# One ring of six buffers for one-hot pieces, 104 of 192 pieces counted where they were searched, C rows issued ahead of pieces

### What is the reference?

```python
x1 = einsum('ij,bcj->bci', spiral_eye, x).transpose(0, 2, 1)   # one-hot (4096, 4096): a permutation
x2 = flip(x1, axis=1)
m1 = mamba(layernorm(x1), ...)                                 # and m2 of x2
    # mamba: in_proj, causal conv of 4 taps, silu, x_proj -> dt, B, C; softplus(dt)
    # h = h * exp(dt * A) + (dt * x) * B;  y = sum over 16 states of h * C   (a scan over 4096 tokens)
    # y = (y + x * D) * silu(z);  out_proj
out = conv_w @ concat(despiral_eye @ m1, despiral_r_eye @ m2) + conv_b
```

### What was edited?

The four search buffers and the two count buffers become one ring of six. Loaded pieces form one stream, sorted by the step that needs them. Of the tiles searched within the steps, all four pieces of tiles 32 to 47 are counted in the steps after their search, and the last two pieces of tiles 12 to 31 too; these 104 pieces are loaded once. The other 88 are loaded again, from step 91 on, and counted in the steps that are free. A buffer is filled again three steps after its piece's last use, in the order of the stream. In an iteration SyncE issues B rows, then C rows, then pieces; before, it was B rows, pieces, C rows.

```diff
-FIND_RING, COUNT_RING = PIECES, 2
+EYE_RING = 6
-EARLY_RING = FIND_RING + COUNT_RING + 10
+EARLY_RING = EYE_RING + 10
...
-COUNT_STEPS = [n * STEPS_PER_UNIT + s for n in range(UNITS) for s in range(STEPS_PER_UNIT)
-               if n >= GATHER_UNITS or s % 2 == 0][:NEYE * PIECES]
-COUNT_AT = {g: p for p, g in enumerate(COUNT_STEPS)}
-
-FIND_RELOAD, COUNT_RELOAD = 3, 3
...
+BUSY_TILES = EARLY_TILES + 4
+REREAD_FROM = FIND_AT[NT - 1] + 4
...
+        self.cell = PIECES * i + h
+        self.need = FIND_AT[i] if find else count_step
...
+def eye_stream():
+    pieces = []
+    for i in range(EARLY_TILES, NEYE):
+        for h in range(PIECES):
+            later = None
+            if i >= NT:
+                later = FIND_AT[i] + 1 + h
+            elif i >= BUSY_TILES and h >= 2:
+                later = FIND_AT[i] + (1 if h == 2 else 3)
+            pieces.append(Piece(i, h, True, later))
+    taken_steps = {p.count_step for p in pieces}
+    counted_cells = {p.cell for p in pieces if p.count_step is not None}
+    free = (g for g in range(REREAD_FROM, UNITS * STEPS_PER_UNIT) if g not in taken_steps)
+    for cell in range(NEYE * PIECES):
+        if cell not in counted_cells:
+            pieces.append(Piece(cell // PIECES, cell % PIECES, False, next(free)))
+    return sorted(pieces, key=lambda p: (p.need, p.i, p.h))
...
+RELOAD = 3
+
+
+def reload_steps():
+    at, last = {}, 0
+    for j in range(EYE_RING, len(STREAM)):
+        p = STREAM[j - EYE_RING]
+        last = max(last, (p.need if p.count_step is None else p.count_step) + RELOAD)
+        at.setdefault(last, []).append(j)
+    return at
...
+    def load_piece(queue, j):
+
+        slot, p = j % EYE_RING, STREAM[j]
+        if j < EYE_RING:
+            last = max(q for q in range(PIECES * EARLY_TILES) if q % EARLY_RING == slot)
+            queue.wait_ge(made, index["f", last // PIECES] + 1)
+        elif STREAM[j - EYE_RING].count_step is None:
+            queue.wait_ge(made, index["f", STREAM[j - EYE_RING].i] + 1)
         else:
...
+            queue.wait_ge(counted, COUNTED[j - EYE_RING])
+        queue.dma_start(lay.eye[slot].rearrange("p (b n) -> p b n", b=PIECE), eye_source(p.cell)).then_inc(eye_ld[slot], 16)
...
             load_b(g)
-            if not again:
-                for i in range(EARLY_TILES, NEYE - 1):
-                    if FIND_AT[i] + FIND_RELOAD == g:
-                        for h in range(PIECES):
-                            load_eye(sp, PIECES * (i + 1) + h)
-                p = COUNT_AT.get(g - COUNT_RELOAD)
-                if p is not None and p + COUNT_RING < NEYE * PIECES:
-                    load_count(sp, p + COUNT_RING)
             if g:
                 load_c(g - 1)
+            if not again:
+                for j in RELOAD_AT.get(g, ()):
+                    load_piece(sp, j)
...
-        def count(p):
-
-            act.wait_ge(count_ld[p % COUNT_RING], 16 * (p // COUNT_RING + 1))
-            nc.scalar.activation(lay.counts[p % COUNT_RING], lay.counts[p % COUNT_RING], ACT.Exp, scale=-3e38,
-                                 accum_out=lay.zeros[:, p:p + 1]).then_inc(counted, 1)
+        def count(j):
+
+            p, piece = STREAM[j], lay.eye[j % EYE_RING]
+            if p.find:
+                act.wait_ge(made, took("f", p.i))
+            act.wait_ge(eye_ld[j % EYE_RING], piece_loads(j))
+            nc.scalar.activation(piece, piece, ACT.Exp, scale=-3e38,
+                                 accum_out=lay.zeros[:, p.cell:p.cell + 1]).then_inc(counted, 1)
```

More of the change, by code:

```diff
@@ L111, in turns, with __init__ @@
-def turns(p):
-    return sum(slot_of(o) == slot_of(p) for o in range(p + 1))
+BUSY_TILES = EARLY_TILES + 4
+REREAD_FROM = FIND_AT[NT - 1] + 4
+class Piece:
+    def __init__(self, i, h, find, count_step):
+        self.i, self.h, self.find, self.count_step = i, h, find, count_step
+        self.cell = PIECES * i + h
[17 more added lines that the diff above has]
+    return sorted(pieces, key=lambda p: (p.need, p.i, p.h))
@@ new lines @@
+STREAM = eye_stream()
+COUNT_ORDER = sorted((j for j, p in enumerate(STREAM) if p.count_step is not None), key=lambda j: STREAM[j].count_step)
+COUNT_AT = {STREAM[j].count_step: j for j in COUNT_ORDER}
+SEARCHED = {p.cell: j for j, p in enumerate(STREAM) if p.find}
+COUNTED = {j: k + 1 for k, j in enumerate(COUNT_ORDER)}
+RELOAD = 3
[6 more added lines that the diff above has]
+    return at
@@ L116, in block_products, with early_turns @@
+RELOAD_AT = reload_steps()
+def early_turns(slot):
+    return sum(p % EARLY_RING == slot for p in range(PIECES * EARLY_TILES))
 def block_products(kind, n):
@@ L208, in __init__ @@
         self.cw_t = [folds.take(KD * DIM).rearrange("p (k n) -> p k n", k=KD) for _ in range(DIRS)]
-        self.eye_words = c.take((FIND_RING + COUNT_RING) * PIECE * P)
+        self.eye_words = c.take(EYE_RING * PIECE * P)
         hb_words = c.take(RING * KI * T)
@@ L213, in __init__ @@
         early = Carve(hb_words)
-        pieces = [self.eye_words[:, i * PIECE * P:(i + 1) * PIECE * P] for i in range(FIND_RING + COUNT_RING)]
-        self.eye = pieces + [early.take(PIECE * P) for _ in range(EARLY_RING - FIND_RING - COUNT_RING)]
-        self.counts = pieces[FIND_RING:]
+        pieces = [self.eye_words[:, i * PIECE * P:(i + 1) * PIECE * P] for i in range(EYE_RING)]
+        self.eye = pieces + [early.take(PIECE * P) for _ in range(EARLY_RING - EYE_RING)]
         self.x_tok = c.take(X_RING * DIM).rearrange("p (i n) -> p i n", i=X_RING)
@@ L402, in scan_phase @@
     eye_ld = [] if again else [sem(f"eye_ld{i}") for i in range(EARLY_RING)]
-    count_ld = [] if again else [sem(f"count_ld{i}") for i in range(COUNT_RING)]
     x_got = [] if again else [sem(f"x_got{i}") for i in range(X_RING)]
@@ L454, in eye_source, with load_early, piece_loads @@
         return t["despiral"][r, 2 * d + half][:, PIECE * h:PIECE * (h + 1), :]
[L456 to L465, removed]
-        else:
[L467 to L470, removed]
+    def load_early(queue, p):
+        slot = p % EARLY_RING
+        if p >= EARLY_RING:
+            queue.wait_ge(made, index["f", (p - EARLY_RING) // PIECES] + 1)
+        queue.dma_start(lay.eye[slot].rearrange("p (b n) -> p b n", b=PIECE), eye_source(p)).then_inc(eye_ld[slot], 16)
+    def load_piece(queue, j):
[5 more added lines that the diff above has]
+            queue.wait_ge(made, index["f", STREAM[j - EYE_RING].i] + 1)
+        else:
+            queue.wait_ge(counted, COUNTED[j - EYE_RING])
+        queue.dma_start(lay.eye[slot].rearrange("p (b n) -> p b n", b=PIECE), eye_source(p.cell)).then_inc(eye_ld[slot], 16)
+    def piece_loads(j):
+        return 16 * (early_turns(j % EYE_RING) + j // EYE_RING + 1)
     def sync_program(sp):
@@ L476, in sync_program @@
             for p in range(2 * PIECES):
-                load_eye(sp, p)
+                load_early(sp, p)
             sp.dma_start(lay.ident, t["ident"]).then_inc(ident_ld, 16)
@@ L482, in sync_program @@
             for p in range(2 * PIECES, 3 * PIECES):
-                load_eye(sp, p)
+                load_early(sp, p)
             weights.load_x(sp, t, 0)
             for p in range(3 * PIECES, 5 * PIECES):
-                load_eye(sp, p)
+                load_early(sp, p)
             weights.load_projections(sp, t, 0)
-            for p in range(5 * PIECES, (EARLY_TILES + 1) * PIECES):
-                load_eye(sp, p)
+            for p in range(5 * PIECES, EARLY_TILES * PIECES):
+                load_early(sp, p)
+            for j in range(PIECES):
+                load_piece(sp, j)
             weights.load_z(sp, t, 0)
@@ L493, in sync_program @@
                 sp.dma_start(lay.cw_t[d], t["conv_w"][d]).then_inc(fold_ld, 16)
-            for p in range(COUNT_RING):
-                load_count(sp, p)
+            for j in range(PIECES, EYE_RING):
+                load_piece(sp, j)
         else:
@@ L548, in make @@
                     p = PIECES * n + b // PIECE
+                    if n < EARLY_TILES:
+                        slot, loads = p % EARLY_RING, 16 * (p // EARLY_RING + 1)
+                    else:
+                        slot, loads = SEARCHED[p] % EYE_RING, piece_loads(SEARCHED[p])
                     if b == 0 and n == 0:
@@ L551, in make @@
                     if b % PIECE == 0:
-                        pe.wait_ge(eye_ld[slot_of(p)], 16 * turns(p))
+                        pe.wait_ge(eye_ld[slot], loads)
                     c = b % PIECE
-                    high = lay.eye[slot_of(p)][:, c * P:(c + 1) * P].bitcast(BF16)[:, 1::2]
+                    high = lay.eye[slot][:, c * P:(c + 1) * P].bitcast(BF16)[:, 1::2]
                     m = nc.tensor.matmul(bank[:, 0:2], high, lay.places_bf[:, b], start=(b == 0), stop=(b == NT - 1))
```

### Where does the old version spend its time?

How to read it: one execution, slowest core, us unless ns; L and a number is a source line. 1 busy time by engine, 2 the same in 40 slices (tenths; PEclk the granted TensorE clock), 3 DMA queues, 4 the chain that set the end, 5 groups by cost and what they waited for, 6 DMA issues and landing times. The chain is left out here.

```text
span 2075.7 us, 26751 instructions; the slowest of 8 cores (2049.2 to 2075.7 us)
## 1 busy us (share of the span) xinstructions
PE 1488.1 (72%) x8290; PEld 1010.0 (49%) x8290; DVE 1724.9 (83%) x1915; ACT 1523.6 (73%) x3302; POOL 1756.3 (85%) x706
## 2 busy tenths in 40 slices
PE   1666687767868676786877768777877767696672
PEld 1233555545555454555555545545555544555462
DVE  0068888989888998988999888979999988989992
ACT  3467677777777778787777869778787868787660
POOL 0078699888998989899998989989999989899993
PEclk9878797888978888897888889798888889799785
DMA  9769778788788878769888898879889899977442
GB/s 265 236 185 282 229 228 248 237 248 281 219 266 236 255 247 255 236 196 268 273 260 282 253 270 267 255 227 283 268 266 279 257 256 242 264 228 239 160 135 77
DMA packets 150543, 501.18 MB, mean 241 GB/s; under 512 B 20560, under 2 KB 30032, under 8 KB 150384
## 3 DMA queue, kind: packets, MB, share of 16 engines
q1 hardware_dynamic: 132240, 472.90, 76.0%
q10 hardware_dynamic: 14304, 20.06, 2.8%
q0 software_dynamic: 3840, 6.32, 1.2%
HBM read 484.53 MB, written 14.68 MB: 240 GB/s over the span
## 5 line engine op out<-in xcount | busy, mean ns | idle before, releaser
L1065 POOL TENSOR_TENSOR arena<-arena 128x2048 f32<-128x2048 f32 x256 | 1161.0, 4535 | 164.4 <-PE y_ps L638 106.5
L1124 DVE TENSOR_TENSOR_SCAN da_ps<-da_ps,arena 128x512 f32<-128x512 f32 x728 | 906.0, 1275 | 80.1 <-ACT da_ps L943 75.1
L943 ACT ACTIVATE da_ps<-arena 128x512 f32<-128x512 f32 x1024 | 688.6, 686 | 25.1 <-ACT arena L750 7.1
L638 PE MATMUL y_ps<-arena 128*128 128x128 f32 x4096 | 561.4, 294 | 101.1 <-POOL arena L1017 97.8
L638 PEld LDWEIGHTS y_ps<-arena 128*128 128x128 f32 x4096 | 509.4, 152 | 215.1 <-POOL arena L1017 113.9
L1130 DVE TENSOR_TENSOR arena<-da_ps,arena 128x512 f32<-128x512 f32 x728 | 468.9, 673 | 101.9 <-DMA arena<-bc_scr 101.6
L1124 DVE TENSOR_TENSOR_SCAN arena<-da_ps,arena 128x512 f32<-128x512 f32 x296 | 370.2, 1262 | 19.2 <-ACT da_ps L943 19.0
L1017 POOL TENSOR_TENSOR arena<-arena 128x512 f32<-128x512 f32 (+1 forms) x256 | 369.8, 1445 | 6.6 <-ACT arena L804 6.6
L587 PE MATMUL g_ps<-arena 128*128 128x512 f32 x512 | 282.8, 698 | 114.0 <-DVE arena L1103 105.0
L781 ACT ACTIVATE arena<-arena 128x1024 f32<-128x1024 f32 x192 | 201.6, 1050 | 75.4 <-DMA arena<-spiral_dram 55.0
L597 PE MATMUL g_ps<-arena 128*128 128x512 f32 x512 | 235.8, 605 | 15.6 <-ACT arena L725 15.4
(11 more groups left out here) (81 smaller groups left out, 1288.9 us busy)
## 6 DMA issues: line engine op xcount, KB each, us to landing
arena<-bc_scr SPq DMA_DIRECT2D x512, 512.0 KB, 6.7
arena<-spiral_dram SPq DMA_DIRECT2D x256, 512.0 KB, 9.0
arena<-despiral_dram SPq DMA_DIRECT2D x128, 512.0 KB, 8.7
tok_scr<-arena ACTq DMA_DIRECT2D x16, 512.0 KB, 7.1
xt_scr<-arena ACTq DMA_DIRECT2D x8, 512.0 KB, 10.4
arena<-xt_scr ACTq DMA_DIRECT2D x8, 512.0 KB, 6.7
arena<-in_proj_dram SPq DMA_DIRECT2D x2, 512.0 KB, 15.5
arena<-out_proj_dram SPq DMA_DIRECT2D x2, 512.0 KB, 12.3
```

The costliest lines, as they stand in the source:

```text
L638: m = nc.tensor.matmul(sums_at(q, b % KH), hb[g % RING][:, b, q * P:(q + 1) * P], ident, is_transpose=True, start=False, stop=last, skip_g ...
L943: nc.scalar.activation(da_ps[:, b], delta(n, k), ACT.Exp, scale=a_neg[n // NCH][:, k, st:st + 1]).then_inc(da_ready, 1)
L1065: nc.gpsimd.tensor_tensor(hb[g % RING].rearrange("p (s k) t -> p s k t", s=2), both, rows_b, ALU.mult).then_inc(bu_ready, 1)
L1124: nc.vector.tensor_tensor_scan(h, da_ps[:, b], hb[g % RING][:, b], where[:, st, k:k + 1], ALU.mult, ALU.add).then_inc(scanned, 1)
```

### How long did it take before?

| | before |
|---|---|
| median of 3 runs | 2077.46 us |
| profiled execution | 2077.57 us, span 2075.7 us on the slowest core |
| spans of the eight cores | 2049.2 to 2075.7 us |
| GpSimd busy | 1756.3 us (85%) |
| VectorE busy | 1724.9 us (83%) |
| ScalarE busy | 1523.6 us (73%) |
| TensorE busy | 1488.1 us (72%) |
| DMA moved | 501.18 MB, mean 241 GB/s |
| issues of B and C rows | 512 of 512 KB |
| issues of pieces | 256 from `spiral`, 128 from `despiral`, 512 KB each |

### What was expected?

GpSimd and VectorE together were taken to bind the steps, as far as transfers let them. Of 82 us from GpSimd at 97% busy, about 60 were taken: 2077 less 60 is 2017 us, range 1970 to 2075.

### Faster or slower?

Run time went down by 3.3%.

The changed kernel takes 2012.53 us (median of 4 runs, 2009.42 to 2013.04), the kernel before, run beside it, 2079.63 us: a ratio of 0.9671, 95% interval 0.9628 to 0.9714. The profiled execution took 2013.04 us, with a span of 2011.2 us on the slowest core; the spans of the eight cores reach from 1994.7 to 2011.2 us.

The account below looks back on a forecast made before the run.

Parts of the forecast that it names:

- GpSimd and VectorE bind together: In the steps both bound the work, as far as transfers let them; GpSimd 91% busy from 420 to 1800 us.
- most of VectorE's wait for C rows would vanish: In the steps, bursts of four pieces split up and C rows going first should remove most of VectorE's 101.6 us.
- The sum: From 420 to 1800 us, GpSimd's 1258.6 us of work at 97% takes 1297.5 us in place of 1380, 82 less.
- The cut from 82 to 60: About 60 of 82 us taken, since TensorE's projections and the order of GpSimd's work leave some waits.
- The risk that TensorE waits out the landing of a tile's last piece: From unit 6, 9.0 us for 16 tiles, 144 us, with half the gain: about 2180 us; slower by over 0.5%: 0.10.

### Why was the prediction right?

**The main cause.** Forecast were 2017 us (1970 to 2075), measured 2012.53 us. 104 loads of 512 KB, second loads of one-hot pieces for ScalarE's count, are gone (501.18 to 446.64 MB), and the transfers that VectorE and ScalarE wait for come earlier. With 104 loads left out of the kernel before, in its old order and with its old buffers (the counts then take what a buffer holds), it took 0.9774 of its time; the whole change took 0.9671. With 104 copies of the same size added to the changed kernel, which nobody waits for, it took 1.0036. The third of the gain that is left comes from the order and the common ring together and from neither alone: C rows ahead of pieces, alone, gave 0.9994; the ring and the fewer loads in the old order 0.9788 (0.9688 to 0.9888), no more than the loads left out; order and fewer loads with the old buffers 0.9875, and with the pieces for the counts issued earlier 2038.1 us, again no better than the loads left out (2037.65 us).

**VectorE's waits, kernel by kernel.** The table sets the span of each profile beside VectorE's waits for C rows (which it multiplies by) and for ScalarE's decays (which its scan needs), and ScalarE's waits for pieces to be counted, all in us:

| kernel | span | C rows | decays | span less both | ScalarE for pieces |
|---|---|---|---|---|---|
| before | 2075.7 | 101.6 | 94.1 | 1880.0 | 75.2 |
| C rows first, alone | 2075.2 | 13.7 | 181.2 | 1880.3 | 121.2 |
| 104 loads left out, alone | 2035.8 | 54.6 | 105.6 | 1875.6 | 31.0 |
| C rows first and loads left out, old buffers | 2060.5 | 10.9 | 165.1 | 1884.5 | 98.3 |
| the same, pieces for the counts issued earlier | 2036.3 | 14.9 | 144.2 | 1877.2 | 25.1 |
| changed, old order | 2028.2 | 46.8 | 98.1 | 1883.3 | 0 |
| changed, 104 copies added | 2095.2 | 76.5 | 133.1 | 1885.6 | 0 |
| changed | 2011.2 | 9.6 | 122.5 | 1879.1 | 0 |

In all eight, the span less these two waits lies between 1876 and 1886 us, of which some 1725 us are VectorE's work and the rest the start and the end. So what counts is the sum of the two waits, not either of them. The row of the order alone shows it best: 88 us less for C rows, 87 us more for decays. But this is an account and not a cause: an engine with the same work in every kernel has to stand still for the rest. GpSimd's account closes as well. The span less its waits ahead of the products (for TensorE's sums, for B rows, and those for which the profile names no releaser) lies between 1911 and 1914 us in all eight; these waits fell from 163.4 us (106.5, 9.6 and 47.3) to 98.7 (81.8, 3.3 and 13.6), by 64.7 us, as much as the span. So the account can't tell which of the two engines sets the time; they stand still together.

Point by point:

- That GpSimd and VectorE bind together, as far as transfers let them: held, as the two accounts above show. From 420 to 1800 us GpSimd went from 91 to 94.5% busy, and the DMA share, 0.83 to 0.89 before, came down to 0.72 to 0.80. Engine work stayed, as forecast: GpSimd 1756.3 us in both kernels, VectorE 1724.9 and 1723.3.
- That most of VectorE's wait for C rows would vanish because bursts are split and C rows go first: it did, 101.6 to 9.6 us. But that this is a gain by itself is refuted by the order alone, which took the same 88 us away and gave nothing: a piece behind a C row also stands behind SyncE's wait for GpSimd ahead of that row (163.0 to 321.5 us in all), comes later to ScalarE's count, and holds up the decays. The prediction did not mention ScalarE's 75.2 us of waiting for pieces at all. In the changed kernel the same wait ahead of C rows is still there, 322.5 us, but its ring loads pieces well ahead of their count, and there the order gains (0.9788 to 0.9671). The sentence of the Trainium skill that bears on this is in "DMA: Bandwidth & Descriptors", section "Queues, rings and completion order": on each DMA engine the descriptors of a ring are consumed in ring order. The trace agrees: in the changed kernel with pieces put back ahead of C rows a C row lands in 7.5 us, with C rows first in 6.2 us (medians of the C rows' issues).
- The sum: GpSimd 97% busy from 420 to 1800 us, as it was from 1800 to 1960 us of the kernel before, would have saved 82 us, of which 60 were taken. Measured there: the same 1258.6 us of GpSimd's work at 94.5% take 1332 us, 48 us less. From 120 to 420 us, which the sum left out, it went from 249.2 to 263.6 us busy of 300; 249.2 us at that rate take 284 us, 16 us less. 48 and 16 make the 64 us by which the span fell. The cut from 82 to 60 was a guess, and two errors, of 12 and 16 us, nearly cancelled: that the number came so close is luck. The 97% itself was read from a stretch without searches, and a lower DMA share did not bring it: from 420 to 880 us the share came down to 0.72, as good as the 0.71 of that stretch, and GpSimd was busy for 93.0%; from 880 to 1800 us it was 95.1 to 95.4% at a share of 0.80.
- The risk that TensorE waits out the landing of a tile's last piece from unit 6 on, 144 us at most (16 times the 9.0 us of a `spiral` piece; these are of `despiral`, which landed in 8.7): the wait is there, 26.1 us in 11 waits, 3.5 us the longest, where the kernel before shows none for these pieces. GpSimd's wait for the sums fell all the same, from 106.5 to 81.8 us; how much of the 26.1 us is in it, no row tells. That most of the 144 us would be hidden held.

What stays open: how much of the loads' share is the engines' time (bytes) and how much ScalarE's counts that need no piece any more. The copies that put the bytes back cost the DMA engines more than the loads (2.7 against 1.8 to 2.2 us each), and a count without its load also has nothing to wait for. A run with the bytes put back at their own price was not tried, nor the ring with all 384 loads. Open too is which part of the ring closes the gap between C rows first, loads left out and pieces issued earlier (2038.1 us) and the changed kernel (2012.53 us), and what GpSimd waited for where the profile names no releaser (47.3 us before, 13.6 after).

### What carries over to other kernels?

Before taking a wait for a gain, add up all waits of the engines that bind, and ask what moves when one is removed: with C rows issued ahead of pieces, and nothing else changed, VectorE's wait for C rows fell from 101.6 to 13.7 us and the kernel was not faster, because the transfers that it had been waiting behind were wanted by another engine in the same loop. In an in-order queue, reordering gives time only if what is put behind has lead to lose, so make the lead first (a ring that is filled well ahead of its use), and fewer bytes before either. And a data set that is used twice, here searched and counted, should be used the second time while it is still in its buffer: leaving out its second loads gave two thirds of this gain.

### What did the runs show of the hardware that had not been expected?

The share of the DMA engines does not tell by itself whether transfers come late. From 420 to 1800 us the kernel before stood at 0.83 to 0.89 (248 to 261 GB/s), and VectorE's waits for C rows and ScalarE's for pieces made 176.8 us in all; the changed kernel stood at 0.72 to 0.80 (229 to 233 GB/s), and they made 9.6 us. But with C rows first and 104 loads left out, in the old buffers, the share was 0.69 to 0.79, no higher than in the changed kernel, and the two waits made 109.2 us. What set those two kernels apart was how far ahead pieces were issued, not the share.

104 copies of 512 KB from DRAM to DRAM added 2.7 us each to the busy time of the 16 DMA engines, while 104 loads of the same size had made up 1.8 to 2.2 us each (worked out above), with the bytes of the queue the same, 472.90 MB, as in the kernel before. The kernels differ in more than this, so the factor, 1.2 to 1.5, is an estimate.
